# Start-up of a six-layer transformer kernel: packed constant loads, query weights ahead of key weights, fewer constant matmul groups in unit 0

### What is the reference?

```python
xn = layernorm(x)                                   # (8, 256, 128)
first = attention(xn, Wq, bq, Wk, bk, Wv, bv)       # 16 blocks of 16 tokens, softmax in each
y = xn
for i in range(6):                                  # DEPTH
    s = shift_tokens(y)                             # upper half of the channels, one token back
    q, k, v = split(s @ Wqkv[i])                    # 16 heads of 64
    q, k = l2norm(q) * q_scale[i], l2norm(k) * k_scale[i]
    q = q * cos * scale + rotate_half(q) * sin * scale
    k = k * cos / scale + rotate_half(k) * sin / scale
    y = local_attention(q, k, v, window=32) @ Wo[i] + y
    y = ffn(shift_tokens(y)) + y                    # layernorm, gated GELU
out = x + first + y
```

### Which lines change?

SyncE's queue takes the query weights ahead of the key weights in each half. The angles, the scales of layer 0 and the scales of layers 1 to 5 of one kind lie in one array, filled row by row on the host, where the scales were broadcast from one row by the transfer; layer 0 needs one transfer per kind in place of two. The mask and the value bias of the first attention lie in one array, with one transfer and a semaphore of their own. GpSimd makes the query tables first. In unit 0 the constant groups on line 1490 go from four of 512 columns and two of 256 to one of 512.

```diff
--- before.py
+++ after.py
...
+ANGLES = TILES * 3 * DIM_HEAD // 2
...
     tables = np.stack([np.concatenate(t, -1) for t in ((ck, -sk, sk), (cq, -sq, sq))], 1)
-    rotary = tables.reshape(TILES, P, 2, 3 * DIM_HEAD // 2).transpose(1, 2, 0, 3)
-
+    return tables.reshape(TILES, P, 2, 3 * DIM_HEAD // 2).transpose(1, 2, 0, 3)
+
+
+def first_mask():
+
+    b = np.arange(P) // BLOCK
+    return np.where(b[:, None] == b[None, :], 0.0, MASKED)
...
-        rotary = sb("rotary", [P, 2, TILES, 3 * DIM_HEAD // 2])
-        scales = sb("scales", [P, 2, DEPTH, DIM_HEAD])
+        rotary = sb("rotary", [P, 2, ANGLES + DEPTH * DIM_HEAD])
...
-        blocks = sb("blocks", [P, P])
+        rows0 = sb("rows0", [P, 2, P])
         wT = sb("wT", [P, 3, DIM])
-        bv = sb("bv", [P, DIM])
...
-        ROTARY, FIRST = 2 * 16, 3 * 16
...
             sp.dma_start(acc[:, :], x_d).then_inc(loaded_x, 16)
             for h in range(2):
-                for i, v in enumerate((ks_d, qs_d)):
+                for i in (Q, K):
                     sp.dma_start(wqkv[:, 0, h, i], wqkv_d[0, h][:, i]).then_inc(loaded_wqkv[0][i][h], 16)
                     if h == 0:
-                        sp.dma_start(scales[:, i, 0:1], v[0:1].partition_broadcast(P)).then_inc(loaded_rotary[i], 16)
-                        sp.dma_start(rotary[:, i], rotary_d[:, i]).then_inc(loaded_rotary[i], 16)
+                        sp.dma_start(rotary[:, i, 0:ANGLES + DIM_HEAD], rotary_d[:, i, 0:ANGLES + DIM_HEAD]).then_inc(loaded_rotary[i], 16)
             for h in range(2):
                 sp.dma_start(wqkv[:, 0, h, V], wqkv_d[0, h][:, V]).then_inc(loaded_wqkv[0][V][h], 16)
             sp.dma_start(wT[:, :, :], wqkvT_d).then_inc(loaded_first, 16)
-            sp.dma_start(blocks[:, :], blocks_d).then_inc(loaded_first, 16)
-            sp.dma_start(bv[:, :], bv_d.partition_broadcast(P)).then_inc(loaded_first, 16)
+            sp.dma_start(rows0[:, :, :], rows_d).then_inc(loaded_rows, 16)
             for h in range(2):
                 load_wo(0, h)
             load_w1(0)
             load_w2(0)
-            for i, v in enumerate((ks_d, qs_d)):
-                sp.dma_start(scales[:, i, 1:DEPTH], v[1:DEPTH].partition_broadcast(P)).then_inc(loaded_scales, 16)
+            for i in (K, Q):
+                sp.dma_start(rotary[:, i, ANGLES + DIM_HEAD:], rotary_d[:, i, ANGLES + DIM_HEAD:]).then_inc(loaded_scales, 16)
...
-                own = rotary[:, i, :, at:at + low].rearrange("p t (a d) -> p t a d", a=1)
-                by = scales[:, i, l:l + 1, scale:scale + n * low].rearrange("p o (a d) -> p o a d", a=n)
+                own = rotary[:, i, 0:ANGLES].rearrange("p (t a d) -> p t a d", t=TILES, a=3)[:, :, at // low:at // low + 1]
+                scale += ANGLES + l * DIM_HEAD
+                by = rotary[:, i, scale:scale + n * low].rearrange("p (o a d) -> p o a d", o=1, a=n)
                 nc.gpsimd.tensor_tensor(out, own.broadcast_to([P, TILES, n, low]), by.broadcast_to([P, TILES, n, low]),
...
-            for i in (K, Q):
-                pool.wait_ge(loaded_rotary[i], ROTARY)
+            for i in (Q, K):
+                pool.wait_ge(loaded_rotary[i], 16)
                 for part in (*COSINES, *SINES):
                     table(0, i, part)
...
             def first_values():
                 dve.wait_ge(v0_done, 1)
-                dve.wait_ge(loaded_first, FIRST)
+                dve.wait_ge(loaded_rows, 16)
                 nc.vector.tensor_tensor(v0, by_tile(stat_bank[:, 0:SEQ]),
-                                        bv[:, :].rearrange("p (o c) -> p o c", o=1).broadcast_to([P, TILES, DIM]),
+                                        rows0[:, 1:2].broadcast_to([P, TILES, DIM]),
                                         ALU.add).then_inc(v0_ready, 1)
 
             def first_below_peak():
                 dve.wait_ge(s0_done, 1)
+                dve.wait_ge(loaded_rows, 16)
                 nc.vector.tensor_tensor(s0, by_tile(mix_bank[:, 0:SEQ]),
-                                        blocks[:, :].rearrange("p (o c) -> p o c", o=1).broadcast_to([P, TILES, P]),
+                                        rows0[:, 0:1].broadcast_to([P, TILES, P]),
                                         ALU.add).then_inc(s0_masked, 1)
                 dve.wait_ge(s0_masked, 1)
                 nc.vector.tensor_reduce(peak0[:, :], s0, AX.X, ALU.max, negate=True).then_inc(peak0_done, 1)
...
             def first_project():
                 pe.wait_ge(xn0_ready, TILES)
-                pe.wait_ge(loaded_first, FIRST)
+                pe.wait_ge(loaded_first, 16)
...
             project(0, 0, Q, (-1, 0, K))
             project(0, 0, K, (-1, 0, K))
-            keep_busy(2, HALF)
+            keep_busy(1, HALF)
             project(0, 1, K, (0, 0, K))
-            keep_busy(1, HALF)
             project(0, 1, Q, (0, 0, Q))
             first_project()
-            keep_busy(1, HALF)
             project(0, 0, V, (0, 1, K))
             first_score()
             mask(0, 0)
             project(1, 0, K, (0, 0, V))
-            keep_busy(1, 2 * P)
             turn_keys(0, 0, (-1, 0, K))
             project(0, 1, V, (0, 1, Q))
-            keep_busy(1, 2 * P)
             turn_queries(0, 0, (0, 0, K))
             project(1, 0, Q, (0, 1, V))
             turn_queries(0, 1, (0, 0, Q))
...
+    scales = np.stack([a["L0_ffn_k_scale"], a["L0_ffn_q_scale"]]).reshape(2, DEPTH * DIM_HEAD)
...
-        "bv": a["L0_attn_bv"],
+        "rows": np.stack([first_mask().astype(f32), np.broadcast_to(a["L0_attn_bv"], (P, DIM))], 1),
         "Wqkv": wqkv,
-        "q_scale": a["L0_ffn_q_scale"],
-        "k_scale": a["L0_ffn_k_scale"],
+        "rotary": np.concatenate([rotary_angles().reshape(P, 2, ANGLES), np.broadcast_to(scales, (P, 2, DEPTH * DIM_HEAD))], 2),
```

More of the change, by code:

```diff
@@ L53, with rotary_angles @@
 VECTORS = sum(n for _, n in VEC.values())
-def shape_constants():
+def rotary_angles():
     f = np.float32
@@ L69, in shape_constants @@
     tables = np.stack([np.concatenate(t, -1) for t in ((ck, -sk, sk), (cq, -sq, sq))], 1)
-    rotary = tables.reshape(TILES, P, 2, 3 * DIM_HEAD // 2).transpose(1, 2, 0, 3)
+    return tables.reshape(TILES, P, 2, 3 * DIM_HEAD // 2).transpose(1, 2, 0, 3)
+def first_mask():
+    b = np.arange(P) // BLOCK
+    return np.where(b[:, None] == b[None, :], 0.0, MASKED)
+def shape_constants():
+    f = np.float32
     r, j = np.arange(P)[:, None], np.arange(2 * WINDOW)[None, :]
@@ L76, in shape_constants @@
     windows = np.stack([first, window], 1)
-    b = np.arange(P) // BLOCK
-    blocks = np.where(b[:, None] == b[None, :], 0.0, MASKED)
     return {n: np.ascontiguousarray(a, dtype=f) for n, a in
-            {"rotary": rotary, "windows": windows, "blocks": blocks, "identity": np.eye(P)}.items()}
+            {"windows": windows, "identity": np.eye(P)}.items()}
 def at_least(eng, sem, value):
@@ L86, in at_least, with layers_kernel @@
         eng.wait_ge(sem, value)
-def layers_kernel(nc, x_d, wqkvT_d, vectors_d, bv_d, wqkv_d, qs_d, ks_d, wo_d, w1_d, w2_d,
-                  rotary_d, windows_d, blocks_d, identity_d, out_d):
+def layers_kernel(nc, x_d, wqkvT_d, vectors_d, rows_d, wqkv_d, rotary_d, wo_d, w1_d, w2_d,
+                  windows_d, identity_d, out_d):
     with ExitStack() as ctx:
@@ L193, in pairs @@
             return [[sem(f"{n}_{h}") for h in range(2)] for n in names.split()]
-        loaded_x, loaded_ident, loaded_windows, loaded_vectors, loaded_scales, loaded_first = sems(
-            "loaded_x loaded_ident loaded_windows loaded_vectors loaded_scales loaded_first")
+        loaded_x, loaded_ident, loaded_windows, loaded_vectors, loaded_scales, loaded_first, loaded_rows = sems(
+            "loaded_x loaded_ident loaded_windows loaded_vectors loaded_scales loaded_first loaded_rows")
         mean_set, zeroed, v2_zeroed, copied16 = sems(
```

### Where does the old version spend its time?

How to read it: one execution, slowest core, us unless ns; L and a number is a source line. 1 busy time by engine, 2 the same in 40 slices (tenths; PEclk the granted TensorE clock), 3 DMA queues, 4 the chain that set the end, 5 groups by cost and what they waited for, 6 DMA issues and landing times.

```text
span 279.0 us, 7592 instructions; the slowest of 8 cores (276.7 to 279.0 us)
## 1 busy us (share of the span) xinstructions
PE 258.2 (93%) x2632; PEld 174.6 (63%) x2632; DVE 216.9 (78%) x561; ACT 193.8 (69%) x354; POOL 164.2 (59%) x182
## 2 busy tenths in 40 slices
PE   7599989999999999999999999999999999799696
PEld 6245666676666667567567576577576566467474
DVE  4279888897897897897897897897897797885633
ACT  6346748769786777777768768768768758567641
POOL 8357946448658558467467467467468565447000
PEclk9689999999999999999999999999999999999999
DMA  4960570741740641633623724703714802301400
GB/s 123 250 179 0 127 215 4 160 165 32 169 143 22 135 173 40 155 149 68 176 84 83 175 88 93 220 14 80 204 60 96 226 7 61 93 2 33 103 11 12
DMA packets 18327, 29.51 MB, mean 106 GB/s; under 512 B 3312, under 2 KB 5616, under 8 KB 18288
## 3 DMA queue, kind: packets, MB, share of 16 engines
q1 hardware_dynamic: 17856, 28.85, 38.8%
q10 hardware_dynamic: 432, 0.16, 0.2%
HBM read 17.07 MB, written 0.13 MB: 62 GB/s over the span
## 4 chain that ended last, share of the span: by engine, by line
PE 44%; DVE 21%; issue 14%; ACT 10%; POOL 5%; DMA 3%; SPq 1%; DVEq 1%; ACTq 0%; POOLq 0%
PE proj L1304 18%; PE turn L1290 9%; PE score L1351 5%; DVE on L925 4%; ACT sq L551 3%; DMA wqkv<-in_Wqkv_dram 3%; ACT L621 3%; PE turn L1490 2%; DVE rcos L866 2%; PE mix L1380 2%; POOL qkr L434 2%; DVE rsin L875 2%; PE stats L1424 2%; DVE den L910 2%; POOL rcos L427 2%
## 5 line engine op out<-in xcount | busy, mean ns | idle before, releaser
L1304 PE MATMUL proj<-wqkv,x_attn 128*128 128x512 f32 x144 | 78.9, 632 | 5.6 <-DMA wqkv<-in_Wqkv_dram 3.4
L427 POOL TENSOR_TENSOR rcos<-rcos,rsin 128x512 f32<-128x512 f32 x24 | 30.5, 1270 | 27.2 <-DVE rsin L875 23.4
L443 POOL TENSOR_TENSOR rsin<-q_raw,tables 128x512 f32<-128x512 f32 x24 | 30.5, 1272 | 22.7 <-ACT q_raw L558 22.7
L866 DVE TENSOR_TENSOR rcos<-proj,tables 128x512 f32<-128x512 f32 x48 | 32.9, 687 | 12.7 <-PE proj L1304 12.0
L551 ACT ACTIVATE sq<-proj 128x512 f32<-128x512 f32 x48 | 28.5, 598 | 15.9 <-DVE rsin L875 7.5
L450 POOL TENSOR_TENSOR rcos<-rcos,rsin 128x512 f32<-128x512 f32 x24 | 30.5, 1273 | 11.4 <-DVE root_h L836 9.7
L457 POOL TENSOR_TENSOR qkr<-rcos,rnorm 128x512 f32<-128x512 f32 x24 | 25.1, 1045 | 17.9 <-DVE rnorm L845 11.5
L581 ACT ACTIVATE k<-turn 64x512 f32<-64x512 f32 x48 | 28.3, 590 | 6.5 <-PE turn L1290 5.8
L1380 PEld LDWEIGHTS mix<-v,pT 128*32 128x32 f32 x768 | 19.8, 109 | 18.7 <-issue 9.6
L852 DVE TENSOR_REDUCE ssum<-sq 128x16 f32<-128x1024 f32 x24 | 29.2, 1218 | 2.5 <-issue 1.4
L1304 PEld LDWEIGHTS proj<-wqkv,x_attn 128*128 128x128 f32 x144 | 22.3, 193 | 13.9 <-issue 12.7
(11 more groups left out here) (116 smaller groups left out, 468.3 us busy)
## 6 DMA issues: line engine op xcount, KB each, us to landing
wqkv<-in_Wqkv_dram SPq DMA_DIRECT2D x36, 256.0 KB, 4.1
v<-vn SPq DMA_DIRECT2D x72, 128.0 KB, 2.4
wo<-in_Wo_dram SPq DMA_DIRECT2D x12, 256.0 KB, 4.4
v<-vn SPq DMA_DIRECT2D x36, 64.0 KB, 2.0
w<-in_W_dram SPq DMA_DIRECT2D x6, 342.0 KB, 4.8
w<-in_W_dram SPq DMA_DIRECT2D x6, 192.0 KB, 4.4
rotary<-in_rotary_dram SPq DMA_DIRECT2D x2, 96.0 KB, 7.6
wT<-in_wqkvT_dram SPq DMA_DIRECT2D x1, 192.0 KB, 6.2
```

Of the source, the lines that this page charges most:

```text
L427: nc.gpsimd.tensor_tensor(rcos[:, h, K], rcos[:, h, K], rsin[:, h, K], ALU.add).then_inc(k_added[h], 1)
L443: nc.gpsimd.tensor_tensor(halves(rsin[:, h, Q]), halves(q_raw[:, h])[:, :, ::-1, :], rotary_table(u, Q, 1), ALU.mult).then_inc(q_rotated_s ...
L866: nc.vector.tensor_tensor(halves(rcos[:, h, i]), halves(proj_bank[i][:, :]), rotary_table(u, i, 0), ALU.mult).then_inc(rotated_cos[i][h], 1)
L1304: nc.tensor.matmul(proj_bank[h if i == V else i][:, :], x_attn[:, tokens(u)], wqkv[:, layer(u) % 2, h, i], start=True, stop=True).then_inc ...
```

### What were the times without the change?

| what | value |
|---|---|
| measured, 3 runs | 280.43 us (279.73 to 280.8) |
| the profiled execution's own time | 280.82 us |
| span of its slowest core (core 2) | 279.0 us; cores 276.7 to 279.0 |
| TensorE busy over the span | 258.2 us (93%) |
| VectorE, ScalarE, GpSimd busy | 78%, 69%, 59% |
| TensorE busy, 8.00 to 11.00 us | 0.00 us |
| TensorE's granted clock, 4 to 8 us | 1.00 |
| granted clock, 8 to 11, 11 to 13, 13 to 15 us | 0.68, 0.50, 0.50 |
| granted clock, 15 to 17, 17 to 20 us | 0.78, 1.00 |
| TensorE busy, 20 to 25, 25 to 30 us | 4.88, 4.91 of 5.00 us |

### What was expected?

TensorE was taken to hold the kernel almost everywhere except its start, where it awaits the query weights. Gains of 2.9 and about 0.6 us sum to 3.5, less 0.3 for later waits, giving 277.2 us, between 275.7 and 279.4.

### Did it help?

The edit saved 0.62% of the run time.

The changed kernel takes 278.73 us (median of 5, 278.01 to 279.0) against 280.43 us (median of 5). The ratio is 0.9938, with a 95% interval of 0.9917 to 0.996: 1.7 us or 0.6% faster.

A forecast was written before the change was run, and what follows sets the result against it.

The forecast's parts named there:

- Query weights ahead of key weights: At the start: query weights first lets their projection begin at about 8 us; keys then come 2.9 us earlier.
- a part of 0.9 us: Key weights land second, 0.9 us before the former second ones, as one issue and the broadcast rows ahead go.
- Query projections at about 8 us: At the start: with query weights first, their projection can begin at about 8 us; normalised input was ready at 7.91 us.
- Keys done at 12.2 us: First key projection: takes 1.9 us and ends at 12.2 us instead of 15.10, 2.9 us earlier, passed down the chain.
- The estimate of the key weights' landing (10.3 us): Load queue at the start: key weights become the second to land, at about 10.3 us.
- The clock: First projections: TensorE's clock will probably have fallen again, so the keys take 1.9 us, half of 3.75.
- The forecast's strongest way to a slower kernel: Projections and transposes at half clock with fewer constant matmuls: 4 to 5 us more, about 281.9 us; slower by over 0.5%: 0.07.
- The constant groups: Group of 0.86 us ahead of the second query projection: removal brings about 0.6 us at first key transposes; others little.
- The 0.3 us for later waits: Later in the chain: 0.3 us taken off the summed gain for waits that appear later.

### Why the prediction came out as it did

The forecast was 277.2 us, between 275.7 and 279.4; the measured time is 278.73 us. The direction and the range held, but the gain was 1.7 us where 3.2 were forecast, and two steps behind it were wrong: what makes the weights arrive earlier, and when the slowest core can use them. That the range held is in part luck, as the first of these was credited to a part of the change that is worth nothing here.

**Main cause.** The gain has two sources of about equal size, and a hold-up took back nearly half of what the change could give. With only the repeated source rows replaced by arrays with one row per partition, the kernel before fell from 280.63 to 279.37 us (ratio 0.9944, 0.9923 to 0.9965). With only the constant groups taken out it fell from 280.56 to 279.5 us (0.9968, 0.9948 to 0.9988). Against that stands a VectorE instruction that GpSimd's clearing of an array holds up on five of eight cores: without that hold the changed kernel took 277.3 us. The two gains alone add up to 0.9%; the change measured 0.6% (0.4 to 0.8), and 0.8% (0.6 to 1.0) with its key loads put first again. That leaves no visible gain for the packing into fewer transfers, which was not tried by itself.

**Query weights ahead of key weights.** The prediction gave the start's gain to this order. That step failed. With the order alone changed in the kernel before, the time was 280.15 us against 280.56 (ratio 1.0005, 0.998 to 1.0031); its query projections did start early, at 7.83 us on the slowest core, but the key angles landed only at 12.0 us and the work behind them waited. With the key loads put first again in the changed kernel it was 278.6 us, as fast as the change. What brings all loads early is the repeated rows' absence: over the eight cores the rate from 4 to 8 us is 137 GB/s before and 206 with only those rows replaced. The prediction counted the repeated rows only as a part of 0.9 us, and the sign of their weight was in its trace: 4.0 us from issue to landing for the fastest weight transfer and 8.9 us for the median, with 144 GB/s from 4 to 8 us at a busy share of 0.60. Two of the loads that repeat a row, the scales of layer 0 with 256 bytes for each partition, were issued ahead of that stretch (1.65 and 3.08 us on core 2); the others were issued after 8 us. So it is probably these two that slowed it, though the run replaced all five.

**Query projections at about 8 us: true on the fast cores, not on the slowest.** This is the step that cost most of the missing gain. The first projection needs the normalised input, and that needs a centring matrix which VectorE makes from the identity. The input's readiness, 7.91 us, was read from core 2, a core on which making this matrix took 0.32 us. In the same execution of the kernel before it took 1.4 to 1.7 us on cores 1, 3 and 5, because the identity landed after GpSimd had started its clearing at 3.64 us, and the instruction ended only behind the clearing. Core 1 before, timeline:

```profile
3.83 1.70 DVE L1038 TENSOR_SCALAR centring<-ident 128x128 f32<-128x128 f32 x1 [0.82 <-DMA ident<-in_identity_dram]
...
10.91 3.75 PE L1304 MATMUL proj<-wqkv,x_attn 128*128 128x512 f32 x4 [0.71 <-DMA wqkv<-in_Wqkv_dram]
```

The hold cost 1.74 us there (first matmul at 5.67 us in place of 3.93), and all of it was hidden: the projections then waited 0.71 us more for the weights. After the change the projections start at 10.02 us on the slowest core and at 7.43 to 8.28 us on the three that are not held, so the wait for weights was shortened only until this one ended later: 1.3 us gained (11.35 to 10.02) where 3.4 (11.35 to 8) had been counted on. With the clearing made to wait for the centring matrix, the changed kernel took 277.3 us; the same wait in the kernel before gave 280.58 us against 280.56. As ratios to the kernel before that is 0.9887 (0.987 to 0.9904) in place of 0.9938 (0.9917 to 0.996): the hold takes 0.5%, or 1.4 us, of what the change could give, and nothing from the kernel before.

**Keys done at 12.2 us.** The slowest core had them at 13.45 us (10.02 plus 3.43), 1.65 us earlier than before, not 2.9. Of these, 1.33 us are the earlier start and 0.32 us a pair of projections at 3.43 in place of 3.75 us. The estimate of the key weights' landing (10.3 us) was too late, which did no harm: on that core no weight transfer took over 7.6 us from its issue, and TensorE was busy for all of 8 to 11 us.

**The clock.** The prediction expected TensorE's clock to have fallen in a wait for the key weights. There was none; the pair of projections on the slowest core still took 3.43 us, because TensorE ran at about half speed there from its first matmuls on (six pieces of 256 columns in 2.93 us, where two of 512 take 0.86 us at full clock). Cores 4 and 7 had come to full speed by about 4.5 us, by the durations of their matmuls, and ran the same pair in 1.98 us. The hold is not all of it: core 0, which was not held, took 3.78 us. What decides when the clock first rises stays open. The forecast's strongest way to a slower kernel, a clock that stays low with fewer constant groups, did not happen here: the next projections on the slowest core (15.64 us) took 1.1 us for two pieces, as at full clock before. With only the groups taken out of the kernel before, it did happen on one core of the profiled execution: a granted clock of 0.56 from 22 to 25 us behind a wait of 2.07 us, and 1.92 us for two pieces.

**The constant groups.** About 0.6 us was forecast. From the key projection of half 1 to the first key transposes it took 7.0 us without them in place of 8.0. The mechanism, real work queued behind a group, was right, and the term was too small by 0.4 us.

**The 0.3 us for later waits.** They were not seen. From the first key transposes to the end of the core's span it took 253.6 us before and 253.7 us after, as the mean over the eight cores. On the slowest cores the transposes came 2.6 us earlier (25.28 to 22.65) and the span was 2.2 us shorter (279.0 to 276.8), which lies within the spread of that last stretch from core to core (252.8 to 254.3 us before).

### What carries over to other kernels?

In a program whose time is that of the slowest of several cores, read the ready time of each input of a join on every core, not on the slowest of before: a delay that strikes some cores and hides behind a longer wait becomes the limit as soon as that wait shrinks. Before reordering loads, look at whether the queue moves bytes at its usual rate; a few transfers that repeat one source row can slow all those behind them, and one copy of the row for each partition, made on the host, took that away (1.3 us here). A group of constant matmuls that keeps TensorE busy belongs only where it waits anyway; where real work is ready, it is paid in full (1.0 us here).

### What was not expected of the hardware?

- Reading one short row of memory for 128 partitions slowed the transfers issued behind it. With such loads (two of them, of 256 bytes a partition, issued before 4 us) the mean rate from 4 to 8 us over the cores was 137 GB/s; with the same bytes read from distinct rows it was 206. It does not strike every core: of 32 cores in four executions with the repeated rows, three had their weights as early as without them (medians 5.4 to 5.7 us from issue), the others at 7.2 to 10.4 us. Why (eight cores reading one row, or each core's own repeats) stays open: no run here separated the two.
- One VectorE instruction that takes 0.23 us by itself took up to 1.92 us when GpSimd cleared an array beside it (2.16 us on one core of one other execution), and ended only when the clearing did (5.53 us). Over the six profiled executions in which the clearing did not wait for the centring matrix, every centring that began at 3.60 us or later was held, and of those that began by 3.56 us all but one were not. So it was decided by differences of under 0.1 us in a transfer's landing, core by core.
- In the first microseconds the granted clock reads 1.00 on cores whose matmuls run at either speed. After the change it read 1.00 from 8 to 13 us both on core 6, where the first four pieces took 3.43 us, and on core 4, where they took 1.98 us. There the durations tell the speed and the records do not. The Trainium skill, "TensorE: Matmul & The Clock Gate", section "Seeing it yourself", says that the recorded clock events on this chip have been observed to be unreliable; the trace agrees, by these two numbers.
- Even with the centring no longer held, cores spread from 272.4 to 275.6 us. The two slowest are those on which the first two projections took 3.7 to 3.8 us, in place of 1.98 us on five of the others. So the start of the clock is probably most of what is left of the spread; this was read from the traces and not tested by a run of its own.
